# Cross attention with image tokens: the other heads' query product placed after the first pair's turn, the first maximum ahead of the third chunk's low part

## The diff under test

The product `q 1` moves, on all three engines, from behind `q 0` to behind the first pair's turn (on ScalarE behind `v 0`). It now lies in the second bank of the second score buffer, and the second score unit waits until it is read. The second score unit comes behind `k1 2` on TensorE, the third maximum product ahead of `k1 1`. On VectorE the first maximum (`m 0 0`) comes ahead of the low part of `k0 2`, and the preparation of the query weights comes ahead of `k1 0` and the norms.

```diff
-        PE_ORDER = stages_of("""k0 0, k1 0, norms, k0 1, q 0, q 1, k0 2, m 0 0, m 0 1, k0 3, k1 1, m 0 2, m 0 3, v 0, turn 0, s 0, s 1, k1 2,
+        PE_ORDER = stages_of("""k0 0, k1 0, norms, k0 1, q 0, k0 2, m 0 0, m 0 1, k0 3, m 0 2, k1 1, m 0 3, v 0, turn 0, q 1, s 0, k1 2, s 1,
             v 1, k1 3, v 2, s 2, v 3, s 3, v 4""")
-        ACT_ORDER = stages_of("""k0 0, k1 0, k0 1, q 0, q 1, k0 2, k0 3, rows 0, rows 1, k1 1, v 0, s 0, k1 2, s 1, v 1, k1 3, rows 2, v 2, s 2,
+        ACT_ORDER = stages_of("""k0 0, k1 0, k0 1, q 0, k0 2, k0 3, rows 0, rows 1, k1 1, v 0, q 1, s 0, k1 2, s 1, v 1, k1 3, rows 2, v 2, s 2,
             v 3, s 3, v 4, read 0""")
-        DVE_ORDER = stages_of("""k0 0, k1 0, norms, weights, k0 1, q 0, q 1, k0 2, m 0 0, m 0 1, k0 3, m 0 2, m 0 3, parts 0, k1 1, turned 0, v 0,
+        DVE_ORDER = stages_of("""k0 0, weights, k1 0, norms, k0 1, q 0, m 0 0, k0 2, m 0 1, k0 3, m 0 2, m 0 3, parts 0, k1 1, turned 0, q 1, v 0,
             rows 1, k1 2, lo 0 0, v 1, k1 3, v 2, rows 2, lo 0 2, v 3, v 4, lo 0 3, m 1 0, m 1 1, m 1 2, m 1 3, parts 1, turned 1""")
...
-        BANKS = {("norms",): val_ps[1][:, 512 - NE * IP:512], ("q", 0): sc_ps[0][:, 0, :], ("q", 1): val_ps[1][:, 0:P]}
+        BANKS = {("norms",): val_ps[1][:, 512 - NE * IP:512], ("q", 0): sc_ps[0][:, 0, :], ("q", 1): sc_ps[1][:, 1, 0:P]}
...
-        BANK_BEFORE = {("k0", 2): ("k0", 0), ("k0", 3): ("k0", 1), ("v", 0): ("k1", 0), ("q", 1): ("norms",), ("k1", 1): ("q", 1),
+        BANK_BEFORE = {("k0", 2): ("k0", 0), ("k0", 3): ("k0", 1), ("v", 0): ("k1", 0), ("q", 1): ("k0", 3), ("k1", 1): ("norms",),
                        ("v", 2): ("v", 0), ("k1", 2): ("k1", 1), ("v", 4): ("v", 1), ("k1", 3): ("k1", 2)}
...
                 if u == 0:
                     pe.wait_ge(max_free, (NCH + 1) * (m + 1))
+                if (m, u) == (0, 1):
+                    pe.wait_ge(pro_dve, DVE_AT["q", 1])
```

## What the kernel has to compute

```python
q   = heads(x @ W_q)                       # 20 heads of 8, 128 queries per core
k_t = heads(text_ehs @ W_k)                # 1597 text tokens of 256
v_t = heads(text_ehs @ W_v)
probs_t  = softmax(q k_t^T * 8**-0.5)
text_out = probs_t @ v_t
qsem = l2norm(probs_t @ text_ehs)          # semantic query, 256 wide
sem  = qsem @ l2norm(ip_ehs)^T             # 4 image tokens
probs_ip = softmax(q k_ip^T * 8**-0.5 + 0.5 * sem) * spatial_mask
ip_out   = probs_ip @ v_ip
out = (text_out + ip_out) @ W_out + b_out + x
```

## The kernel as it stood

| | before |
|---|---|
| time, median of 3 runs | 146.69 us (146.46 to 146.82) |
| time of the profiled execution | 147.09 us |
| its span on the slowest core, core 4 | 145.3 us |
| spans of the 8 cores | 143.9 to 145.3 us |
| TensorE busy | 138.2 us (95%) |
| VectorE busy | 93.9 us (65%) |
| ScalarE busy | 88.9 us (61%) |
| GpSimd busy | 53.5 us (37%) |

### One profiled run, no edit

One profiled execution on the slowest core, in us unless ns is written; L12 is line 12 of the kernel. 1 busy time (PEld: TensorE's weight loads), 2 busy tenths in 40 slices (PEclk: granted clock), 3 DMA queues, 4 the chain that ended last, 5 costly groups with the idle time before them and its releaser, 6 DMA issues.

```text
span 145.3 us, 3198 instructions; the slowest of 8 cores (143.9 to 145.3 us)
## 1 busy us (share of the span) xinstructions
PE 138.2 (95%) x1283; PEld 107.8 (74%) x1283; DVE 93.9 (65%) x176; ACT 88.9 (61%) x178; POOL 53.5 (37%) x63
## 2 busy tenths in 40 slices
PE   7989979999999899999999999999999999999982
PEld 7886667775777577787787787778778888888761
DVE  0025896599786888976785885867867744062652
ACT  3033659980396696875866867858849855740240
POOL 5802696542006061073251440630710710628110
PEclk9999999999999999999999999999999999999997
DMA  4898810066700000000000000000000000000000
GB/s 81 177 262 269 284 38 18 0 164 167 219 2 2 5 0 0 5 2 0 5 0 0 5 0 0 0 5 0 0 5 0 2 5 0 0 5 0 0 2 23
DMA packets 5693, 6.35 MB, mean 44 GB/s; under 512 B 1427, under 2 KB 5086, under 8 KB 5678
## 3 DMA queue, kind: packets, MB, share of 16 engines
q1 hardware_dynamic: 5150, 5.71, 14.3%
q10 hardware_dynamic: 528, 0.44, 1.4%
HBM read 4.69 MB, written 0.08 MB: 33 GB/s over the span
## 4 chain that ended last, share of the span: by engine, by line
PE 77%; DVE 11%; DMA 4%; ACT 3%; issue 2%; SPq 0%; DVEq 0%
PE val_ps L1039 22%; PE val_ps L1040 19%; PE val_ps L1042 18%; DVE mx L741 5%; DMA cT_raw<-in_ctxT 4%; PE sc_ps L1007 4%; PE val_ps L899 3%; PE max_ps L973 3%; DVE p_lo L313 2%; PE sc_ps L899 2%; PE max_ps L919 1%; ACT aug L573 1%; DVE aug L668 1%; DVE k_stack L684 1%; PE val_ps L982 1%
## 5 line engine op out<-in xcount | busy, mean ns | idle before, releaser
L1039 PE MATMUL val_ps<-aug,p_hi 128*128 128x269 f16 (+1 forms) x260 | 71.8, 279 | 0.6 <-DVE p_lo L313 0.5
L1040 PE MATMUL val_ps<-aug,p_hi 128*128 128x269 f16 (+1 forms) x260 | 71.4, 278 | 0.0
L1042 PE MATMUL val_ps<-aug,p_lo 128*128 128x269 f16 x240 | 66.7, 278 | 0.0
L593 ACT ACTIVATE p<-sc_ps 128x1024 f32<-128x1024 f32 (+1 forms) x40 | 34.9, 872 | 14.6 <-PE sc_ps L1007 14.6
L741 DVE TENSOR_REDUCE mx<-max_ps 128x2 f32<-128x1024 f32 (+2 forms) x30 | 33.9, 1131 | 13.6 <-PE max_ps L973 8.6
L595 ACT ACTIVATE p_hi<-sc_ps 128x1024 f16<-128x1024 f32 (+1 forms) x40 | 34.9, 873 | 0.0
L319 POOL COPY aug<-v_parts 128x208 f16<-128x208 f16 (+2 forms) x21 | 11.5, 549 | 59.5 <-PE val_ps L1040 59.5
L1039 PEld LDWEIGHTS val_ps<-aug,p_hi 128*128 128x128 f16 (+1 forms) x260 | 25.3, 97 | 7.9 <-issue 1.1
L1040 PEld LDWEIGHTS val_ps<-aug,p_hi 128*128 128x128 f16 (+1 forms) x260 | 25.5, 98 | 3.8
L1042 PEld LDWEIGHTS val_ps<-aug,p_lo 128*128 128x128 f16 x240 | 23.4, 98 | 4.2
L313 DVE TENSOR_TENSOR p_lo<-p,p_hi 128x1024 f16<-128x1024 f32 x20 | 24.5, 1226 | 2.4 <-ACT p_hi L595 2.1
(11 more groups left out here) (135 smaller groups left out, 138.2 us busy)
## 6 DMA issues: line engine op xcount, KB each, us to landing
c_rows<-in_ctx SPq DMA_DIRECT2D x3, 512.0 KB, 10.9
cT_raw<-in_ctxT SPq DMA_DIRECT2D x4, 208.0 KB, 7.0
k_stack<-k_hi SPq DMA_DIRECT2D x8, 103.8 KB, 2.4
image_sb<-in_image SPq DMA_DIRECT2D x1, 536.5 KB, 4.7
cT_raw<-in_ctxT SPq DMA_DIRECT2D x1, 416.0 KB, 8.3
k_stack<-k_lo SPq DMA_DIRECT2D x4, 103.8 KB, 2.4
cT_raw<-in_ctxT SPq DMA_DIRECT2D x1, 349.0 KB, 8.6
values_sb<-in_values SPq DMA_DIRECT2D x1, 228.0 KB, 10.2
```

Source lines behind the costliest of these rows:

```text
L593: nc.scalar.activation(p_32[0:n, :, s0:s0 + k, :].rearrange("p a s q -> p a (s q)"), src, ACT.Exp, bias=P_SHIFT, scale=S_SCALE)
L1039: nc.tensor.matmul(acc, hi, x_hi, start=(s == 0), stop=False)
L1040: last = nc.tensor.matmul(acc, hi, x_lo, start=False, stop=(s == NT - 1))
L1042: nc.tensor.matmul(acc, p_lo[:, par, a, s, :], x_hi, start=False, stop=False)
```

## A guess before measuring

TensorE was taken to limit the value phase and, once the maxima end earlier, the prologue. Closing its gaps of 0.42 + 0.37 = 0.79 us, less about 0.2, gave about 0.6 us: 146.1 us, from 145.6 to 146.7.

## Timing with the edit

Run time stayed within half a per cent, down by 0.47%.

| | before | after |
|---|---|---|
| time, median | 146.81 us (8 runs) | 146.12 us (7 of 8 runs) |
| ratio to before | | 0.9953 (95%: 0.9941 to 0.9966) |
| span of the slowest core | 145.3 us (core 4) | 144.3 us (core 3) |
| TensorE busy | 138.2 us | 137.4 us |
| VectorE busy | 93.9 us | 94.0 us |

What follows compares the result with a forecast made beforehand.

Steps and rivals of the forecast that it cites:

- Only the prologue counts: Value phase: TensorE has no gap (40.00 us busy of 40.00), so the change is worth what it advances the first value product.
- The maxima end about 1 us earlier: Prologue, VectorE: the first maximum starts once its product ends, no longer behind the 0.65 us low part; maxima about 1 us earlier.
- The displaced query product of the other heads fills the wait between turn and scores: Prologue, TensorE: the moved product (0.61 us) fills the 0.37 us wait between turn and first scores.
- The gain up to the scores: Prologue, TensorE: both gaps close, 0.42 + 0.37 = 0.79 us, less about 0.2 for the longer product; about 0.6 us.
- TensorE's work stays the same, and behind the scores the earlier start is passed on: Prologue: TensorE's work up to the scores is unchanged; ScalarE, busy 9.48 of 10.20 us after them, passes on the earlier start.
- the second score unit behind the key chunk: Behind the first scores: the second score unit stands behind a 1.6 us key chunk, so ScalarE may wait for it.
- The later copies: Query copies start about 7 us later and push the key copies, needed much later; named as possibly taking from the gain.

## Looking back

### Why the time came out as predicted, and which terms did not

The kernel got 0.69 us faster (146.81 to 146.12 us, ratio 0.9953, 0.9941 to 0.9966). The main cause is that TensorE, which in the prologue waited twice for VectorE, 0.42 us before the turn and 0.37 us before the first scores, waits for it no longer; with the query weights ready earlier, the first score product comes 1.09 us earlier counted from the first key chunk's second piece, and 0.30 us of that is given back right behind it. The prediction had the right time (146.1 us, a gain of 0.6 us from the 146.69 us that it started from) by a sum with two wrong sizes that mostly cancelled: the gain up to the scores was 0.49 us too small, and a loss of 0.30 us behind them was not in it. That the number fits so well is partly luck.

**Only the prologue counts: right.** The prediction said that the value phase leaves TensorE no gap (40.00 us busy of 40.00), so that the change is worth what it advances the first value product. In the profiles of the two kernels and of six variants of them, on all 64 cores, 113.6 to 113.8 us passed from the first value product to the end. The Trainium skill ("Perfetto Trace Analysis", section "Identifying the Most-Contended Engine") warns that the busy share of matmuls is no good measure of how close TensorE is to its peak. By that rule a full row proves little by itself; here the nearly constant 113.6 us shows that the end moved one for one with the first value product.

**The maxima end about 1 us earlier: right.** The fourth maximum ended 8.19 us behind the start of the first query product before and 7.25 us after, 0.94 us less. The prediction gave as reasons the query product taken out from before the third chunk and the first maximum put ahead of that chunk's low part. A third reason was not named: the third maximum's product now stands ahead of the other heads' second key chunk on TensorE. With the first maximum put ahead and nothing else changed, nothing was gained (9.61 us from the first query product to the first scores, 9.60 before), as the third maximum then waited 0.30 us for its product; with that product early as well it was 9.20 us and the time 0.9969 of before. And with the changed kernel's first maximum put back behind the low part, the stretch grew from 8.81 to 9.29 us, as TensorE waited 0.44 us for the first maximum.

**The displaced query product of the other heads fills the wait between turn and scores: right.** With the other heads' query product moved behind the turn and nothing else changed, the 0.37 us wait was filled, and the stretch from the first query product to the scores lost 0.38 us (9.22 us, time 0.9973 of before), but the 0.42 us wait before the turn stayed. The move and the reordering of the maxima attack different waits, and each alone gives 0.4 us.

**The gain up to the scores is the two waits, 0.42 + 0.37 us, less about 0.2 because the displaced product is longer than the wait it fills, so about 0.6 us: too small, and its 0.2 had another cause.** The gain measured 1.09 us, 0.30 us ahead of the first query product and 0.79 us from there to the scores. The missing term is the preparation of the query weights, which the prediction did not count at all. With it put back behind the norms, and all else as in the changed kernel, the first scores came 0.40 us later on cores that waited for no data, and the time was 146.37 us, 0.9971 of before. The row of the kernel before that would have told it is TensorE's weight load (PEld) for the first query product on core 4, which had waited 0.46 us for VectorE's copy:

```profile
11.87 0.52 PEld L885 LDWEIGHTS sc_ps<-query_sb,wq_stack 80*128 80x128 f32 x4 [0.46 <-DVE wq_stack L283]
```

Without the early weights the reordering and the move together measured 0.69 us up to the scores, close to the 0.6 us of the sum but made up in another way. If both waits go and the work stays the same, the gain is the whole 0.79 us, as the product's length is part of that work. The traces show 0.90 us of waits closed, as one of 0.13 us between the third and the fourth maximum's products went too and 0.02 us stayed ahead of the turn, and 0.21 us of longer work in all. That is what two key chunks added between which the third maximum's product now stands (1.59 and 1.61 us from start to start instead of 1.49 and 1.50); the other differences cancel.

**TensorE's work stays the same, and behind the scores the earlier start is passed on: the step that failed.** The prediction let the whole gain pass through the stretch from the first scores to the first value product. This stretch grew from 10.20 to 10.50 us on every core. The prediction did name the second score unit behind the key chunk as something that might take from the gain, but on the wrong engine: ScalarE, it said, might wait for that unit, and it did not. Its second pair of exponentials began 24.14 - 21.47 = 2.67 us behind the first score product before and 22.88 - 20.22 = 2.66 us after. TensorE itself took longer for the same products. Before, these are the lines of its timeline on core 4:

```profile
21.47 0.62 PE L1007 MATMUL sc_ps<-q_max,k_stack 32*128 32x128 f16 x16 [0.37 <-DVE q_max L760]
22.02 1.66 PE L899 MATMUL val_ps<-cT_raw,keys_sb 128*128 128x416 f32 x4
23.52 1.83 PE L919 MATMUL max_ps<-values_sb,cT_raw 128*128 128x164 f32 x12
25.19 1.55 PE L899 MATMUL val_ps<-cT_raw,keys_sb 128*128 128x413 f32 x4
```

From start to start the 16 score products took 0.55 us, the key chunk 1.50, the value products 1.67, in sum 3.72 us. After, on core 3, the two halves of the scores took 0.33 us each, the key chunk 1.59 and the value products 1.77, in sum 24.24 - 20.22 = 4.02 us. Two more changes between 32-row float16 products and 128-row float32 products cost 0.30 us in all, with no wait in the trace. With the score units together again and the query product in another free bank, the stretch was 10.19 us and the time 145.64 us, 0.9913 of before.

The kernel before shows the same price further on. Its value products come in groups of 12 of one shape: the group at 23.52 us has float32 products on both sides and took 1.67 us to the next start, the next one has scores behind it, and the third has scores on both sides:

```profile
26.58 1.83 PE L919 MATMUL val_ps<-values_sb,cT_raw 128*128 128x164 f32 x12
28.35 0.40 PE L1007 MATMUL sc_ps<-q_max,k_stack 32*128 32x128 f16 x8
28.67 1.94 PE L919 MATMUL max_ps<-values_sb,cT_raw 128*128 128x164 f32 x12
30.54 0.27 PE L1007 MATMUL sc_ps<-q_max,k_stack 32*125 32x128 f16 x2
```

These took 28.35 - 26.58 = 1.77 and 30.54 - 28.67 = 1.87 us, so each side with scores costs the group 0.10 us. A group of 8 scores took 28.67 - 28.35 = 0.32 us, more than half of the 0.55 us of 16. The 0.30 us could have been estimated from these rows.

**The later copies: right.** The prediction said that the copies of the queries start about 7 us later and push the copies of the keys, which are needed much later. The queries' copies began at 21.01 us (core 3) instead of 14.45 us (core 4), the keys' at 28.96 instead of 27.99 us, and TensorE's list of waits has no wait for them.

**What is left: 1.09 - 0.30 = 0.79 us on a core that waits for no data, against 0.69 us measured.** The difference lies inside the interval (0.50 to 0.87 us). The traces offer a reason that was not tested by a run of its own: an earlier TensorE reaches the point where data set the pace. Three cores of the changed kernel waited 0.2 to 0.3 us for a key chunk's data, and of the kernel before one did. On core 2 ScalarE came late to the high part that VectorE's low part needs ahead of the scores, since it had been waiting for the context rows:

```profile
15.87 1.06 ACT L573 ACTIVATE aug<-c_rows 128x1024 f16<-128x1024 f32 x1 [1.00 <-DMA c_rows<-in_ctx]
...
18.21 0.50 ACT L567 ACTIVATE k_hi<-val_ps 128x416 f16<-128x416 f32 x1
```

The scores of that core then waited 0.59 us for VectorE, though the turn had come at 18.17 us, earlier than on any other core.

### What to carry to other kernels

A wait of the limiting engine in a dependent chain can be filled with independent work or shortened at its source. Here each gave 0.4 us of 146.8, and for the second every engine's order had to fit: the first maximum ahead of a low part was worth nothing while the third maximum's product stood behind an unrelated 1.57 us chunk, and 0.48 us once it stood ahead. The Trainium skill ("Perfetto Trace Analysis", section "Optimization Strategy") advises to find what releases each gap and make that start sooner; putting the first maximum ahead and nothing else, which moved that maximum but not the turn (the gap before it grew from 0.42 to 0.72 us, and the scores came as late as before), shows that the releaser's whole chain has to be followed, also through the limiting engine's own order. When short products are placed between others, count the changes between the two kinds as well as the work: the same 32 products, 16 of them for scores, took 3.72 us in one order and 4.02 us in the other.

### What the runs showed of the hardware that was not expected

- TensorE took 0.30 us longer for the same instructions when eight 32-row float16 score products stood between two float32 groups instead of beside the other eight. It is spread over the neighbours: 0.09 us on the key chunk, 0.10 us on the value products and 0.10 us on the scores. In the kernel before, groups of 12 equal float32 products took 1.67, 1.77 and 1.87 us with scores on none, one and both of their sides. Whether the number format, the count of rows or the weight loads cause it was not separated.
- The place of a small product mattered by 0.09 us: turn to scores took 0.74 us with the query product in the second score buffer's bank (three kernels), and 0.65 us with it in the second maximum bank (two kernels), the same on all cores that waited for nothing else. In the first place the product also carried a wait for a low part that had long been made; whether the bank or this extra wait costs the 0.09 us stays open.
- From the first query product to the first value product the prologue repeats to 0.01 or 0.02 us on cores that wait for no data and between kernels of the same order, while the products of the first key chunk's second piece start anywhere from 5.8 to 7.7 us. A change of 0.1 us can be read from stretches of the timeline where the time of the whole kernel can't show it.
